# Column attention: the load of x behind the last row of maxima instead of in front of it

**Profiler page.** How to read it: one execution, slowest core, us unless ns; L and a number is a source line. 1 busy time by engine, 2 the same in 40 slices (tenths; PEclk the granted TensorE clock), 3 DMA queues, 4 the chain that set the end, 5 groups by cost and what they waited for, 6 DMA issues and landing times. The chain is left out here.

```text
span 1952.3 us, 28973 instructions
## 1 busy us (share of the span) xinstructions
PE 1796.9 (92%) x9832; PEld 1345.2 (69%) x9832; DVE 1283.7 (66%) x2549; ACT 755.2 (39%) x1406; POOL 692.1 (35%) x495
## 2 busy tenths in 40 slices
PE   5999999999996999999999634999999999999996
PEld 2554554545446888989889523888888888888885
DVE  6676676667546788888888655676555555555543
ACT  2776776767662222222222101323333333333321
POOL 6465565565551000000000002334344443535342
PEclk9999999999997999999999856999999999999998
DMA  6555555554511111011010121324333344334231
GB/s 171 135 132 146 136 138 142 135 151 119 144 37 66 41 37 64 32 64 63 34 64 33 54 108 29 138 92 130 111 105 114 103 135 123 118 97 124 92 104 26
DMA packets 128836, 189.81 MB, mean 97 GB/s; under 512 B 39640, under 2 KB 39640, under 8 KB 128736
## 3 DMA queue, kind: packets, MB, share of 16 engines
q1 hardware_dynamic: 99984, 145.04, 25.3%
q0 software_dynamic: 7808, 18.36, 4.5%
q10 hardware_dynamic: 20944, 25.14, 4.0%
HBM read 112.23 MB, written 25.41 MB: 71 GB/s over the span
## 5 line engine op out<-in xcount | busy, mean ns | idle before, releaser
L561 DVE TENSOR_REDUCE maxima<-ps_s 128x1 fp32r<-128x512 f32 x512 | 322.2, 683 | 170.4 <-PE ps_s L657 168.9
L1595 POOL TENSOR_TENSOR w_lo<-w_raw,w_hi 128x512 fp32r<-128x512 f32 x128 | 222.4, 1738 | 420.4 <-ACT w_hi L1588 416.3
L438 ACT ACTIVATE probs<-ps_st 128x512 f32<-128x512 f32 x512 | 271.0, 601 | 95.3 <-PE ps_st L665 93.9
L657 PE MATMUL ps_s<-k_stack,q_stack 96*128 96x512 f32 x512 | 248.1, 491 | 16.1 <-DMA q_stack<-q_nat 8.4
L1753 ACT ACTIVATE hidden<-ps_h 128x512 f32<-128x512 f32 x128 | 76.6, 599 | 455.4 <-PE ps_h L1876 455.4
L1803 DVE CAST hidden_hi<-hidden 128x512 fp32r<-128x512 f32 x128 | 56.8, 444 | 297.3 <-PE ps_y L1890 149.0
L657 PEld LDWEIGHTS ps_s<-k_stack,q_stack 96*128 96x128 f32 x512 | 158.5, 310 | 116.1 <-DVE maxima L561 55.8
L665 PE MATMUL ps_st<-q_stack,k_stack 97*128 97x512 f32 x512 | 208.7, 410 | 15.3 <-DMA q_stack<-maxima 9.6
L1602 DVE TENSOR_TENSOR w_lo<-w_raw,w_hi 128x512 fp32r<-128x512 f32 x128 | 217.1, 1697 | 0.0
L1876 PE MATMUL ps_h<-rows_t_hi,w_hi 128*128 128x512 f32 x512 | 204.7, 400 | 1.4 <-DVE rows_t_lo L1781 1.4
L870 POOL TENSOR_TENSOR mem_lo<-mem_raw,mem_hi 128x1024 fp32r<-128x1024 f32 x16 | 38.4, 2402 | 470.2 <-ACT mem_hi L910 470.2
(11 more groups left out here) (245 smaller groups left out, 3477.7 us busy)
## 6 DMA issues: line engine op xcount, KB each, us to landing
w_raw<-in_L_ffn_W SPq DMA_DIRECT2D x64, 1024.0 KB, 7.4
k_stack<-k_nat SPq DMA_DIRECT2D x128, 128.0 KB, 2.8
q_stack<-q_nat SPq DMA_DIRECT2D x120, 128.0 KB, 2.6
ctx_nat<-in_ctx SPq DMA_DIRECT2D x32, 256.0 KB, 3.2
k_stack<-k_nat SPq DMA_DIRECT2D x128, 64.0 KB, 3.2
mem_raw<-in_ctx SPq DMA_DIRECT2D x16, 512.0 KB, 3.6
xhat_d<-xhat ACTq DMA_DIRECT2D x16, 512.0 KB, 3.5
out_x<-x_res ACTq DMA_DIRECT2D x16, 512.0 KB, 4.3
```

The lines of the kernel that those rows point to most:

```text
L438: nc.scalar.activation(probs[:, (NT * t + k) % CHUNKS, h, :], ps_st[n % RING][:], ACT.Exp, scale=SCALE).then_inc(ring_read, 1)
L561: nc.vector.tensor_reduce(maxima[:, h, j:j + 1], ps_s[n % RING][:], AX, ALU.max).then_inc(reduced, 1)
L657: nc.tensor.matmul(ps_s[n % RING][:], q[:, j, :], k_stack[0:STACK, t % KBUFS, h, :], start=True, stop=True).then_inc(s_done, 1)
L1595: self.nc.gpsimd.tensor_tensor(self.w1[1][:, r], self.raw(t)[0], self.w1[0][:, r], ALU.subtract).then_inc(self.w1_lo_done, 1)
```

**Starting point.**

| what | value |
|---|---|
| time, median of 3 runs | 1951.9 us (1950.74 to 1961.49) |
| profiled execution | 1954.43 us, its span 1952.3 us |
| mean granted TensorE clock | 0.955 |
| TensorE matmul busy | 1796.9 us (92%) |
| VectorE, ScalarE, GpSimd busy | 1283.7, 755.2, 692.1 us |
| column attention, 55 to 593 us of the span | TensorE busy 510.14 of 538.00 us, clock 0.97 |

**Task.**

```python
def _L0_xattn_ref(q, k, v):            # b, 256, 512 each; h = 8
    qh = q.reshape(b * h, d // h, m)   # 32 rows to a head
    kh = k.reshape(b * h, d // h, -1)
    vh = v.reshape(b * h, c // h, -1)
    qk = jnp.einsum('bdm,bdn->bmn', qh, kh) * scale
    sm = jax.nn.softmax(qk, axis=-1)
    return jnp.einsum('bmn,bcn->bcm', sm, vh).reshape(b, c, m)

x = x + jnp.tanh(g_xattn[0]) * _L0_xattn_ref(_layernorm(x), ctx_2048, ctx_2048)
x = x + jnp.tanh(g_ffn[0])   * _L0_ffn_ref(_layernorm(x), ...)
x = x + jnp.tanh(g_xattn[1]) * _L1_xattn_ref(_layernorm(x), ctx_2048, mask)
x = x + jnp.tanh(g_ffn[1])   * _L1_ffn_ref(_layernorm(x), ...)
```

**Change tried.** In the sync engine's loop, in every even tile, the load of two tiles of x is issued behind the transfer of the fourth row of maxima, which includes the wait for VectorE in `move_max`, instead of in front of it. Nothing else differs.

```diff
                 move_max(t + 1, 2)
                 stack_k(t + 3, (2, 3))
+                move_max(t + 1, 3)
                 if t % 2 == 0:
                     q, n = t // QUAD + 2, t % QUAD
                     load_x(q, n, n + 2, x_loaded[(2 * q + n // 2) % 4])
-                move_max(t + 1, 3)
                 if t == TILES - 6:
```

**Forecast.** TensorE was taken to set the pace in column attention; six stalls worth 19 us, less 3 us for the late queue and 0.5 us for the start, gave 15.5 us gained: 1936.4 us, range 1930 to 1948.

**After the run.** Faster: a run takes 0.76% less time than it did.

| what | before | after |
|---|---|---|
| time, median of 7 runs each | 1951.48 us (1950.1 to 1961.49) | 1936.66 us (1932.05 to 1944.34) |
| ratio after to before | | 0.9924, 95% interval 0.9898 to 0.9949 |
| profiled execution, its span | 1954.43 us, 1952.3 us | 1933.58 us, 1931.4 us |
| mean granted TensorE clock in it | 0.955 | 0.966 |
| column attention ends (first transpose of the next stage) | 595.6 us | 575.5 us |

The account below looks back on a forecast made before the run.

Parts of the forecast that it names:

- Which loads matter: Column attention: only the x load of every second even tile has a stall behind it; the other half gains nothing.
- Why the row was late: Sync queue: the row issued behind the 512 KB x load lands 3.5 us after issue; without x ahead, 2.4 us.
- The price of a stall: TensorE in column attention: a stall plus the products at clock 0.5 behind it costs 3.15 us, six 19 us.
- What is given back: Nearly full sync queue: the next tile's last row lands late, costing 0.5 us a stall and 0.5 us once.
- the sign: Whole kernel: faster by over 0.5% at chance 0.76, within 0.5% at 0.19, slower at 0.05.

**Why the prediction was right in its time, and where two of its terms missed.**

Predicted were 1936.4 us, measured were 1936.66 us. The main cause of the gain is shown: before the change, TensorE stood idle six times in column attention, 9.6 us together, for a 2 KB row of maxima that the sync engine had issued directly behind a 512 KB load of x. Behind that load the row took 3.5 us to land, in front of it 2.0 us, and it is issued 0.65 us earlier too. All six waits are gone.

- **Which loads matter: right.** The prediction said that only every second x load has a stall behind it and that moving the others gains nothing. With only the stalling loads moved the ratio was 0.9923 (0.9897 to 0.9949), that of the whole change; with only the others moved it was 1.0008 (0.9987 to 1.0028).
- **Why the row was late: right.** The prediction took the shorter landing from a row that had no x load ahead of it (2.4 us). With x behind the row and a 1 KB load in its old place the row landed in 1.9 us and the kernel took 1939.17 us, so the cause was the payload, and at most in small part the place in the queue.
- **The price of a stall: the step that failed.** The prediction said that "a stall with its aftermath is worth 3.15 us, and six 19 us". The 3.15 us were read from one tile in which the clock fell behind the stall. The idleness, 1.0 to 2.2 us a stall, is always lost; the other 1.7 us only where the clock falls. That was so behind five of six stalls in the first profile of the kernel before, which its own trace showed (behind the stall that ended at 435.72 the clock was 1.00), behind three of six in a second profile of the same kernel, and behind one of six in the kernel with only the other loads moved. That last execution, with six stalls and one fall, ended column attention at 584.8 us against 575.5 us with the change: 9.3 us, nearly the stalls alone. Of the 14.8 us between the medians some 8 us are idleness: at like mean clocks, 0.960 to 0.962, eleven executions of the kernel before average 1948.1 us and seven of the kernel after 1939.8 us, and the stalls less the growth of other waits come to 7.3 and 8.4 us in two pairs of profiles. The other 6.5 us go with the clock: its mean was 0.958 in 36 executions of the kernel before and 0.957 with only the other loads moved, but 0.961 to 0.962 in the change and in the three other kernels without the long stalls. How many of the slow stretches a stall brings about is not shown, as the clock also fell where TensorE had waited for no row.
- **What is given back: overestimated.** The prediction took off 3.5 us, 0.5 us a stall and 0.5 us once for the start, because the row of the next tile would land at 242.8 where it was wanted at 242.4. In the trace after it was issued at 234.37, landed 2.1 us later, at 236.5, and the product that needed it ran at 236.6 without a gap. The spacing in the queue was as forecast, 13.3 us from the first transfer of q to this row; but the queue had started 0.3 us earlier beside TensorE (4.08 us behind the products with v that open the tile, where it had been 4.37 us), and the landing was 2.1 us and not 2.4 us. What was given back came elsewhere and was less: TensorE's other waits grew by 2.3 us in the first pair of profiles (those for VectorE from 6.1 to 7.4 us, for ScalarE from 2.9 to 3.7 us, for the stack of q from 1.3 to 1.5 us) and by 0.5 us in the second.

So the wait, its cause and the sign were right, and the time owes its closeness to luck, to two misses that cancel: the stalls were put at 19 us where the whole gain between the medians is 14.8 us, and the 3.5 us taken off for a late row never came; other waits took 0.5 to 2.3 us. The profile from which the price was read was of an execution with many falls; between it and the profile of the change attention did get 20.1 us shorter. The Trainium skill, "TensorE: Matmul & The Clock Gate", section "What's actually happening", says that the monitor behind the clock runs free of the kernel, so that the same kernel runs a different number of products cold from run to run; five and three falls behind like stalls, in two executions of the kernel before, agree.

**What to carry to other kernels.**

A small transfer that an engine waits for belongs in front of a large one that nobody needs soon: look in the queue's timeline for what was issued directly ahead of the late one, and compare its landing with that of the same transfer elsewhere. Price a stall of TensorE by its idle time first, and add the slow stretch behind it only as often as several executions show it; one profile tells neither how often the clock falls nor what the median pays for it. Where a queue is nearly full, a late arrival need not come back in the next tile: check the spacing of the issues, then the slack of each.

**What the runs showed of the hardware that was not expected.**

- Stalls of the same length in the same place (1.0 to 2.2 us, in a stage where TensorE is otherwise busy) were followed by the lower clock in five and three of six cases in two executions of the kernel before, and in one of six with only the harmless loads moved. Stalls of 0.2 to 0.8 us, with three 1 KB loads put in front of the row, had none directly behind them. Yet in the kernel before the clock also fell at 120 and 464 us, where TensorE had just waited twice for 0.3 to 0.35 us.
- The sync engine's slot for a transfer depends on its form: 0.62 to 0.65 us for a row of maxima or a load of x, 0.48 us for a load of 1 KB to one partition, and 1.06 us for three of these, 0.35 us each.
- 512 KB issued just ahead on the same queue lengthened the landing of a 2 KB row from 1.9 or 2.0 us to 3.5 to 3.8 us, once 4.1 us. Four stack transfers of 64 and 128 KB straight ahead of the fourth row of maxima of a tile (218.09 in the kernel after) left it at 2.0 us; but the third row, with stack transfers ahead of and behind it, took 3.8 us in the kernel before (issued at 220.78), which no run explains and which cost nothing, as it is wanted later.
